# Scan, norm, convolution and norm as one layer of a decoder kernel

### Which function is being tuned?

```python
params = einsum('btc,dc->btd', x, W) + b
gates, values = split(params, 2)
hidden = associative_scan(sigmoid(gates), tanh(values))
x = _layernorm(x + hidden)

kv = einsum('bhil,bhjl->bijhl', k_, v_)
y = irfft(rfft(kv, n=2L) * rfft(ssm_kernel, n=2L), n=2L)[..., :L]
out = y + kv * D
out = einsum('bijhl,bhil->bjhl', out, q_)
x = _layernorm(x + out)
```

### What was edited?

One layer, `front_layer`, takes the place of the scan layer, the convolution layer and the norm layer. The convolution's units begin when groups 0 and 1 (eight batches) are normed. The norm of groups 2 and 3 is done in pieces between units 0 to 11, and units of the second half wait for it. The second norm's groups 0 and 1 are measured between units 20 and 27, and its groups 2 and 3 come after the last unit. The results of units go to a ring of eight buffers. The Toeplitz tiles are loaded ahead of the later parts of x, and all sixteen heads' skip terms are put on their diagonals before the first scan. The routed sublayer's weights and the weights to be centred are loaded from the start; the centring is split around ScalarE's share of the norms. A sigmoid of one column is done early. TensorE's sum of scan result and x for the last group, done directly into its banks, goes; GpSimd now adds all four groups. The routed sublayer's constants are computed between units 9 and 15.

```diff
-        with ExitStack() as conv_ctx:
-            conv = ConvWeights(conv_ctx, sbuf, nc)
-            layer(scan_layer, conv)
-            layer(conv_layer, conv)
-        with ExitStack() as quant_ctx:
-            quant = Quant(quant_ctx, sbuf) if stop > 3 else None
...
-                with ExitStack() as routed_ctx:
-                    routed = RoutedWeights(routed_ctx, sbuf, nc)
-                    layer(norm_layer, "n1", from_channels=True, ahead=routed)
-                    if stop > 2:
-                        layer(routed_layer, routed, causal)
...
-def norm_layer(tag, nc, io, sem, sbuf, X, XT, small, ident, ps, col, cols, from_channels=False,
...
-class ConvWeights:
...
-def conv_banks(ps, n):
...
-def scan_layer(conv, nc, io, sem, sbuf, X, XT, small, ident, ps, col, cols):
...
-def conv_layer(conv, nc, io, sem, sbuf, X, XT, small, ident, ps, col, cols):
...
-def centre_weights(ctx, act, d_raw, d_centred, s_sum, s_mean, s_shift, s_fold, io, sbuf, col, cols):
...
         io["centred"] = nc.dram_tensor("centred", (2 * PAIRS, P, PIECES, UW), F32, kind="Internal").ap()
         args = dict(nc=nc, io=io, sem=sem, sbuf=sbuf, X=X, XT=XT, small=small, ident=ident, ps=ps,
                     col=col, cols=cols)
+        with ExitStack() as routed_ctx:
+            routed = RoutedWeights(routed_ctx, sbuf, nc)
+            layer(front_layer, routed)
+            quant = Quant(routed_ctx, sbuf) if stop > 3 else None
             with ExitStack() as causal_ctx:
                 causal = CausalWeights(causal_ctx, sbuf, nc) if stop > 2 else None
+                if stop > 2:
+                    layer(routed_layer, routed, causal)
                 if stop > 3:
                     layer(causal_layer, causal, row_stats, quant)
...
+class RowNorm:
...
+    def dve_rows(self, tg):
+        return range(4 * tg, 4 * tg + 2) if tg in self.shared else range(0)
+    def act_rows(self, tg):
+        return range(4 * tg + len(self.dve_rows(tg)), 4 * tg + 4)
+    def tile(self, b):
+        return self.ps[self.pairs[b // 4][b % 4 // 2]][:, (b % 2) * C:(b % 2 + 1) * C]
+    def turn(self, pe, tg):
+        for b in range(4 * tg, 4 * tg + 4):
+            for k in range(CB):
+                mm = pe.transpose(self.tile(b)[:, k * P:(k + 1) * P], self.XT[:, k, b * S:(b + 1) * S], self.ident[:, :])
+            if b % 2:
+                mm.then_inc(self.turned, 1)
+    def statistics(self, dve, b):
+        if b % 2 == 0:
+            dve.wait_ge(self.turned, b // 2 + 1)
+        dve.bn_stats(self.row_stats[:, b, :], self.tile(b)).then_inc(self.rows, 1)
+    def moments(self, dve, b):
+        dve.wait_ge(self.rows, b + 1)
+        dve.bn_aggr(self.mean_var[:, b, :], self.row_stats[:, b, :]).then_inc(self.means, 1)
+    def deviations(self, pool, power, tg):
+        g = self.group(tg)
+        pool.wait_ge(self.means, 4 * tg + 4)
+        pool.tensor_scalar(self.spread[:, g], self.mean_var[:, g, 1], LN_EPS, None, ALU.add).then_inc(self.spreads, 1)
+        pool.wait_ge(self.spreads, tg + 1)
+        pool.tensor_tensor(self.rstd[:, g], self.spread[:, g], power[:, g], ALU.pow).then_inc(self.rstds, 1)
+    def shifted(self, dve, tg):
+        g = self.group(tg)
+        dve.wait_ge(self.rstds, tg + 1)
+        dve.scalar_tensor_tensor(self.shift[:, g], self.mean_var[:, g, 0], -1.0, self.rstd[:, g], ALU.mult, ALU.mult
+                                 ).then_inc(self.shifts, 1)
+    def normed_by_dve(self, dve, tg):
+        for b in self.dve_rows(tg):
+            dve.tensor_scalar(self.X[:, b, :], self.tile(b), self.mean_var[:, b, 0:1], self.rstd[:, b:b + 1],
+                              ALU.subtract, ALU.mult).then_inc(self.by_dve, 1)
+    def normed_by_act(self, act, tg):
+        act.wait_ge(self.shifts, tg + 1)
+        for b in self.act_rows(tg):
+            act.activation(self.X[:, b, :], self.tile(b), ACT.Identity, bias=self.shift[:, b:b + 1],
+                           scale=self.rstd[:, b:b + 1]).then_inc(self.by_act, 1)
+    def back(self, pe, tg):
+        pe.wait_ge(self.by_act, sum(len(self.act_rows(t)) for t in range(tg + 1)))
+        if tg in self.shared:
+            pe.wait_ge(self.by_dve, sum(len(self.dve_rows(t)) for t in range(tg + 1)))
+        for k in range(CB):
+            for j in range(4):
+                mm = pe.transpose(self.ps[self.pairs[tg][k]][:, j * P:(j + 1) * P],
+                                  self.X[:, tg * 4 + j, k * P:(k + 1) * P], self.ident[:, :])
+            mm.then_inc(self.backs, 1)
+    def keep_by_act(self, act, tg, ks):
+        for k in ks:
+            act.wait_ge(self.backs, CB * tg + k + 1)
+            act.activation(self.XT[:, k, tg * W512:(tg + 1) * W512], self.ps[self.pairs[tg][k]][:, :], ACT.Copy
+                           ).then_inc(self.kept, 1)
+    def keep_by_dve(self, dve, tg, k):
+        dve.wait_ge(self.backs, CB * tg + k + 1)
+        dve.tensor_copy(self.XT[:, k, tg * W512:(tg + 1) * W512], self.ps[self.pairs[tg][k]][:, :]
+                        ).then_inc(self.kept_late, 1)
+class Centring:
+    def __init__(self, ctx, sem, sbuf):
+        self.raw = sbuf(ctx, "raw_weights", [P, 2 * PAIRS, PIECES, UW], F32)
+        self.fold = sbuf(ctx, "fold", [P, 4, CB], F32)
+        self.total = sbuf(ctx, "head_sums", [P, 2, PIECES, 4], F32)
+        self.loaded, self.stored = [sem(f"b_raw{w}") for w in range(2 * PAIRS)], sem("b_centred")
+        self.summed, self.means, self.shifted, self.folded = (sem("b_" + n) for n in ("sum", "mean", "shift", "fold"))
     def load(self, sp, io):
+        for w in range(2 * PAIRS):
+            cross, p = divmod(w, PAIRS)
+            sp.dma_start(self.raw[:, w, :, :], io["wcross" if cross else "wself"][2 * p:2 * p + 2, :, :].rearrange(
+                "g (k p) n -> p (g k) n", p=P)).then_inc(self.loaded[w], 16)
...
+    def weight(self, act, io, w):
+        heads = [(i, h) for i in range(PIECES) for h in range(4 if i < CB else 2)]
+        cross, raw, total = w // PAIRS, self.raw, self.total
+        act.wait_ge(self.loaded[w], 16)
...
+        act.wait_ge(self.summed, len(heads) * (w + 1))
...
+        act.wait_ge(self.means, 2 * w + 2)
...
+        act.dma_start(io["centred"][w, :, :, :], raw[:, w, :, :]).then_inc(self.stored, 16)
+def front_layer(routed, nc, io, sem, sbuf, X, XT, small, ident, ps, col, cols):
+    UNITS, RING = 2 * CH, 8
     ctx = ExitStack()
...
+        res = sbuf(ctx, "res", [P, RING, CB, HB * CD], F32)
+        n0 = RowNorm("n0", (0, 1), ((4, 5), (6, 7), (0, 1), (4, 5)), ctx, sem, sbuf, X, XT, ps, ident)
+        n1 = RowNorm("n1", (2, 3), ((0, 1), (4, 5), (2, 3), (6, 7)), ctx, sem, sbuf, X, XT, ps, ident)
+        centring = Centring(ctx, sem, sbuf)
...
+        def result(n):
+            return res[:, n % RING, :, :].rearrange("p k (b j) -> p k b j", j=CD)
+        def conv_banks(n):
+            return (ps[6], ps[7]) if n % 2 else (ps[2], ps[3])
...
                 sp.dma_start(wa[:, :, :], io["wa"].rearrange("(k p) n -> p k n", p=P)).then_inc(d_w, 16)
                 sp.dma_start(small[:, :], io["small"]).then_inc(d_small, 16)
+                sp.dma_start(tz[:, :, :], io["toep"].rearrange("h p n -> p h n")).then_inc(d_tz, 16)
                 for tg in range(1, NTG):
                     sp.dma_start(xin[:, :, tg * W512:(tg + 1) * W512],
                                  io["xT"].rearrange("(k p) n -> p k n", p=P)[:, :, tg * W512:(tg + 1) * W512]
                                  ).then_inc(d_x[tg], 16)
+                sp.dma_start(ct[:, :, :], io["ctxR"].rearrange("k p n -> p k n")).then_inc(d_ct, 16)
+                routed.load(sp, io)
+                centring.load(sp, io)
...
+                def summed(tg):
+                    pe.wait_ge(s_sum, tg + 1)
+                    n0.turn(pe, tg)
+                def convolve(n):
+                    t, (lo, hi) = tz[:, n % CH, :], conv_banks(n)
+                    pe.wait_ge(s_kv, n + 1)
+                    if n >= 2:
+                        pe.wait_ge(s_prod, 2 * (n - 1))
+                    pe.matmul(lo[:, :], t[:, 0:P], kv[:, n % 2, 0, :], start=True, stop=True)
+                    pe.matmul(hi[:, :], t[:, P:C], kv[:, n % 2, 0, :], start=True, stop=False)
+                    pe.matmul(hi[:, :], t[:, 0:P], kv[:, n % 2, 1, :], start=False, stop=True).then_inc(s_conv, 1)
...
                 values(0, range(4))
                 values(1, range(4))
                 values(2, range(1))
+                summed(0)
                 values(2, range(1, 4))
                 values(3, range(1))
+                summed(1)
                 values(3, range(1, 4))
+                n0.back(pe, 0)
+                n0.back(pe, 1)
+                pe.wait_ge(s_act, 4 * (NTG - 1) + 2)
+                summed(2)
                 pe.wait_ge(s_act, 4 * NTG)
+                pe.wait_ge(s_diag, CH)
+                convolve(0)
+                pe.wait_ge(n0.kept, 2 * CB)
+                convolve(1)
+                for n in range(2, UNITS):
```

(181 more changed lines are left out.)

### Where does the old version spend its time?

How to read it: one execution, slowest core, us unless ns; L and a number is a source line. 1 busy time by engine, 2 the same in 40 slices (tenths; PEclk the granted TensorE clock), 3 DMA queues, 4 the chain that set the end, 5 groups by cost and what they waited for, 6 DMA issues and landing times. The chain is left out here.

```text
span 1476.4 us, 27679 instructions
## 1 busy us (share of the span) xinstructions
PE 1348.9 (91%) x8297; PEld 1100.1 (75%) x8314; DVE 1074.8 (73%) x2574; ACT 934.8 (63%) x3137; POOL 868.5 (59%) x1023
## 2 busy tenths in 40 slices
PE   9897578897689999999999999999999988999992
PEld 4443466664279999999988888888888865888881
DVE  5897757898768888888887887877778857333332
ACT  2497437776658788788887777777776645222222
POOL 4585116776047677676886766756756722445543
PEclk9998769999899999999999999999999999999996
DMA  5533110000010001000011010100000165233334
GB/s 186 184 159 120 35 43 2 1 2 2 1 44 30 16 1 55 2 31 18 20 31 40 5 41 1 44 1 1 2 1 30 44 214 193 47 55 51 51 45 127
DMA packets 46084, 72.76 MB, mean 49 GB/s; under 512 B 4044, under 2 KB 32660, under 8 KB 43636
## 3 DMA queue, kind: packets, MB, share of 16 engines
q1 hardware_dynamic: 32804, 43.47, 8.8%
q0 software_dynamic: 7488, 10.23, 4.2%
q10 hardware_dynamic: 5648, 17.30, 3.0%
HBM read 50.94 MB, written 20.05 MB: 48 GB/s over the span
## 5 line engine op out<-in xcount | busy, mean ns | idle before, releaser
L1856 ACT ACTIVATE pr_<-ps,neg_ 128x128 f32<-128x128 f32 x512 | 181.3, 366 | 73.0 <-DVE neg_ L1973 72.2
L1914 POOL TENSOR_TENSOR rstd<-var,half 128x6 f32<-128x6 f32 x128 | 172.2, 1346 | 10.3 <-POOL var L1909 0.6
L1873 ACT ACTIVATE y<-ps,invsm 128x128 bf16<-128x128 f32 x512 | 145.9, 369 | 25.6 <-PE ps L1787 25.4
L1909 POOL TENSOR_TENSOR var<-stat,deps 128x6 f32<-128x6 f32 x128 | 25.6, 200 | 223.9 <-DVE stat L1953 223.9
L1925 POOL TENSOR_TENSOR z<-t,m 128x512 fp32r<-128x512 f32 x128 | 148.8, 1162 | 1.7 <-DVE t L1999 1.7
L1769 PE MATMUL ps<-qkt 128*128 128x128 f32 x1024 | 144.5, 284 | 2.3 <-ACT qkt L1848 2.1
L1769 PEld LDWEIGHTS ps<-qkt 128*128 128x128 f32 x1024 | 124.0, 191 | 29.6 <-issue 26.9
L1798 PE MATMUL ps<-phi,z 128*128 128x256 f32 x512 | 137.9, 301 | 0.7 <-POOL z L1925 0.5
L1918 POOL TENSOR_TENSOR pr_<-pr_,rec_ 128x512 f32<-128x512 f32 x128 | 133.4, 1042 | 3.4 <-DVE rec_ L1980 3.4
L1787 PE MATMUL ps<-XT 128*128 128x256 f32 x512 | 132.1, 380 | 0.6 <-ACT XT L1864 0.6
L1798 PE MATMUL ps<-plo,z 128*128 128x256 f32 x512 | 127.6, 282 | 0.0
(11 more groups left out here) (355 smaller groups left out, 3945.1 us busy)
## 6 DMA issues: line engine op xcount, KB each, us to landing
centred<-raw_weights ACTq DMA_DIRECT2D x8, 1024.0 KB, 4.0
w_low<-w_dram SPq DMA_DIRECT2D x8, 1024.0 KB, 9.6
aw_st<-centred SPq DMA_DIRECT2D x7, 1024.0 KB, 4.9
raw_weights<-wself_dram ACTq DMA_DIRECT2D x4, 1024.0 KB, 9.2
raw_weights<-wcross_dram ACTq DMA_DIRECT2D x4, 1024.0 KB, 14.5
w<-w_dram SPq DMA_DIRECT2D x2, 2048.0 KB, 20.2
aw_rows<-wproj_dram SPq DMA_DIRECT2D x7, 512.0 KB, 3.9
tz<-toep_dram SPq DMA_DIRECT2D x1, 2048.0 KB, 13.5
```

The lines of the kernel that those rows point to most:

```text
L1856: ins = act.activation(pr[:, u.par, h, :], bS[:, h * S:(h + 1) * S], ACT.Exp, bias=neg[:, u.par, h:h + 1], accum_out=tot[:, u.par, h:h + 1])
L1873: ins = act.activation(y[:, u.par, h * S:(h + 1) * S], bO[:, h * S:(h + 1) * S], ACT.Copy, scale=invsm[:, head:head + 1])
L1914: pool.tensor_tensor(rstd[:, u.par, 0:6], v, half[:, :], ALU.pow).then_inc(s_rstd, 1)
```

### How long did it take before?

| | before |
|---|---|
| median of three runs | 1477.21 us |
| profiled execution, its own time | 1478.3 us |
| profiled execution, span | 1476.4 us |
| PE busy | 1348.9 us (91%) |
| DVE busy | 1074.8 us (73%) |
| ACT busy | 934.8 us (63%) |
| POOL busy | 868.5 us (59%) |
| mean granted TensorE clock | 0.961 |

### What was expected?

PE and DVE were taken as full in the units (30.00 and 29.44 of 30 us). The terms sum to 7 - 8 + 14 = 13 us won, less nothing downstream, so 1464 us, range 1457 to 1472 us.

### Faster or slower?

The edit saved 0.76% of the run time.

The changed kernel took 1465.41 us (median of 4 runs, 1463.24 to 1469.72) against 1477.56 us before (median of 4, 1474.93 to 1478.66): a ratio of the means of 0.9924, 95% interval 0.9896 to 0.9952. So 12 us are won by the medians and 11 by the means, and at least 7. The profiled execution was the slowest of the four, 1469.72 us, with a span of 1468.0 us against 1476.4; its span is therefore only 8.4 us shorter.

What follows compares the result with a forecast made beforehand.

Steps and rivals of the forecast that it cites:

- Start: First unit's multiply, at 54.29 us before, was to come at about 47.5 us with eight batches normed: 7 us won.
- Units: Convolution's units, 84.6 us before: statistics and transposes put between them cost time on full PE and DVE, 8 us lost.
- Tail: Last unit's end to the routed layer's first matmul, 25.5 us before: about 11.5 us left, 14 us won.
- Nothing downstream: From the routed layer's first matmul on the code is the same, so nothing of the 13 us is lost there.
- The way to the other side: Inserted pieces stall the conv banks, units take over 20 us longer, PE at half clock: about 1481 us; slower 0.04.

### Why was the prediction right, and where its terms were off?

The main cause of the 12 us is double, and both halves are mainly waits, not work. First, the wait for a store at a layer's end: in the kernel before ScalarE's last store was issued at 140.18 us, after the last unit, it landed at 144.1 us, and the next layer's first transpose came at 145.07 us; with that store issued 8 us earlier, its weight left uncentred and all else kept, it came at 139.69 us, the routed layer (the sublayer behind the changed part) started 5.6 us earlier and the kernel took 1468.19 us against 1475.48. In the changed kernel the last store is issued at 122.93 us. Second, the units' start on eight normed batches: with all sixteen normed first and the rest as changed, the routed layer started 6.3 us later (159.27 against 152.99), and the kernel took 1470.33 us against 1465.41; without the second norm's interleaving the same step was worth 5.5 us (158.18 against 152.65). One layer with nothing interleaved took 1471.28 us, 5.7 us less than before.

Point by point:

- The direction and the size held (1464 us forecast, 1465.41 measured), and so did the signs of the three terms, in us up to the routed layer's start: 7 for an earlier start of the convolution's units, 8 lost in the units, 14 won in the tail behind them, against 10.2, 11.9 and 13.0. That the total came within 2 us of the forecast is in part luck: the first two terms were off by 3.2 and 3.9 us and cancel, and a loss further down was left out.
- Start (the first unit's multiply, moved ahead because units begin on eight normed batches), forecast 7 us, measured 10.2: mis-sized. The last scan was expected 1 us later and ended 1.9 us earlier (42.36 against 44.24 us). The sixteen diagonals took 9.3 us between the scans before, and 4.3 us ahead of the first scan in the changed kernel. Before, three of the sixteen took 2.44, 1.06 and 2.43 us, each until 0.15 us after the end of a sum or product of GpSimd, and the others 0.33 to 0.34 us; with GpSimd idle all took 0.34 to 0.35 us.
- Units, forecast 8 us lost, measured 11.9: mis-sized. The prediction took VectorE and TensorE both as full there, so that whatever is put between units costs time. For VectorE that was near enough. Its statistics, moments and constants took 7.9 us where 7 were said; left out were four shifts of 0.62 us, 2.5 us, and that 16 adds would go from 283 to 702 ns, 6.7 us. These 17 us of instructions made the units 11.9 us longer, as VectorE's idle time fell from 3.5 to 1.1 us and neighbouring instructions overlap. TensorE, busy for all of 30 us before, was busy for 28.93 of them now and waited for VectorE. With GpSimd's products taken out the adds took 275 ns, and the units 88.9 us instead of 96.5.
- Tail, forecast 14 us won, measured 13.0: right in size. It was 25.5 us before, 20.2 with the last store alone issued early, 17.7 in one layer with nothing interleaved, and 12.5 in the changed kernel. But the prediction did not price the second norm's interleaving by itself, which is in its units and in its tail. With its groups 0 and 1 put behind the units the tail was 4.7 us longer and the units 5.2 us shorter, and the kernel took 1467.26 us: that part moved time and won none that stands out of the spread of executions.
- "Nothing downstream", the claim that the routed layer and what follows would take as long as before, was the step that failed. In the changed kernel's tail the granted clock was down to 0.50, which is 1.2 GHz, and was back at 1.00 only 5.4 us into the routed layer, whose 64 matmuls took 10.3 us instead of 7.65. The kernel before had 0.50 in its tail too, from 139.9 to 150.2 and from 153.6 to 160.4 us, but was back at 1.00 when the routed layer began. The other kernels with one layer had the loss as well: these matmuls took 9.5 us with nothing interleaved, 10.5 with the second norm put behind the units and 10.7 with the first norm whole before them. With 13 matmuls whose results nobody uses in the tail's gaps they took 7.7 us again and the kernel 1461.56 us. This loss of 2.7 us and the smaller sum, 11.4 instead of 13, leave 8.7 us in the profiled execution; the medians of separate executions differ by 12. Executions spread by some 6 us (1463.24 to 1469.72), so the difference between 8.7 and 12 is not explained further, and part of the agreement with the forecast may be this spread.
- The way to the other side, units over 20 us longer and PE at half clock in the gaps, did not come: the units grew by 11.9 us and the clock in them stayed 1.00 (it was 0.98 before, with 0.50 from 54.6 to 58.0 us). Its 1481 us would have needed units 25 us longer; with 20 us and the other two terms the sum is 1476 us.

### What carries over to other kernels?

At the end of a stage look for the wait that ends last, with its issue time: a store whose completion nobody needs yet can hold all engines, and issuing it earlier gave here nearly what merging the stages gave (5.6 of 6.2 us). Putting work between the iterations of a loop whose VectorE is 98% busy (29.44 of 30 us) won nothing here by itself; starting that loop earlier, so that it covers a chain of waits between engines, does. After removing work from a tail, look at the granted clock at the head of what follows, and when it comes back.

### What did the runs show of the hardware?

VectorE's add of two SBUF operands took 273 ns at the least and 1126 ns at the most in the changed kernel, beside GpSimd's products of 1047 ns each, and 255 to 293 ns without them; the same engine's multiply with one operand in PSUM kept its 0.68 us in both. Before, the sixteen adds took 282 to 291 ns each, with the same products of GpSimd in the units; 14 of them began 0.23 us ahead of the next product, none while one ran, so the same instruction was held up or not by its place in time. Of the changed kernel's 16 adds, 13 began while a product ran, and each of these ended 0.14 to 0.16 us after it. In the kernel with one layer and nothing interleaved the first five took 0.27 to 0.28 us, up to 83.5 us, and from 88.5 us on nine in a row took 0.53 to 0.92 us. The Trainium skill, SBUF — State Buffer, section "SBUF: two separate sides", states that VectorE and GpSimd share a port pair under an exclusive lock, which whichever starts first keeps for the whole instruction, and that a VectorE operation with two SBUF inputs takes part in it against a GpSimd operation that reads SBUF. The traces agree: the longest add is about one add plus most of one product (273 + 1047 ns against 1126).

The granted clock fell twice within the 12.5 us of the tail. PE was busy for 0.88 of 3.60 us up to 140.6 us at 1.00, and then for 2.77 of 2.80 us at 0.63, so the first fall came after the gap, while PE was already at work again. At 144.8 us it was back; PE was then busy for 1.39 of 3.40 us at 1.00, and from 148.2 us the clock was 0.50 again, up to 158.4 us, with PE busy throughout from 153 us on. The Trainium skill, TensorE: Matmul & The Clock Gate, section "What's actually happening", states that the array runs at 1.2 GHz by default and that activity raises it to 2.4; the 13 matmuls that kept it at 1.00 agree.
